# Reading a projection out of PSUM with ScalarE and scaling it with GpSimd, in a scan and feed-forward kernel

## The chip, the cores and the metric

The kernel runs on one core of a Trainium2 chip. The metric is the device time of one execution in microseconds; where several were timed, the median. Engines: TensorE (PE in the profile, with its weight loads as PEld), VectorE (DVE), ScalarE (ACT), GpSimd (POOL) and SyncE (SP), which issues most DMAs here.

## The reference

The input is x of 4 sequences of 512 tokens with 512 channels. A state-space layer comes first, then a feed-forward layer, each with a residual and a layer norm:

```python
xp = einsum('bld,rd->blr', x, x_proj_w)          # 16 columns for dt, 16 for B, 16 for C
dt = softplus(einsum('blr,dr->bld', dt_in, dt_proj_w) + dt_proj_b)
h  = exp(dt * A) * h + dt * B * x                # a recurrence over time, 16 states a channel
y  = sum_n(h * C) + D * x
x2 = layernorm(x + y)
g, u = x2 @ (gate_wq * gate_scale).T, x2 @ (up_wq * up_scale).T
z  = (silu(g) * u) @ (down_wq * down_scale[:, None]).T     # 1792 to 512
out = layernorm(x2 + z)
```

The weights of the feed-forward layer are whole numbers from -128 to 127 with one scale for each output column. `down_scale` therefore multiplies column by column the 512 outputs of the last projection. This product is the one that the change moves.

## The kernel before

The 2048 tokens are cut into 8 units of 256 tokens. A unit has two chunks of 128 tokens (c = 0 and 1). The program goes through rounds r = 0 to 9, each of 16 steps (s = 0 to 15). In round r three units are in work: unit r is scanned, one of the 16 states in each step; unit r-1 goes through the feed-forward layer; unit r-2 is finished (residual, second layer norm, output). Every engine's queue is written out by hand as the same double loop over r and s, so an instruction waits behind all that its engine was given before it.

A step of the scan has this chain. GpSimd forms `dBx` two steps ahead (L684). ScalarE forms the decays in PSUM, four activations a step (`exps`, L498). VectorE runs the recurrence (`scan`, L797). TensorE transposes the result to tokens (`h_to_tok`, L366), one chunk after the other, each only after VectorE has emptied that chunk's bank in the step before. VectorE multiplies by C and adds up in `acc` (`add`, L811, once a chunk). `h_to_tok` of a step stands in TensorE's queue at the next step.

At the turn from one round to the next come, in this order: the last adds of the unit, the moments of the first layer norm on VectorE (L816 to L825), `rstd` and `nmr` on GpSimd (`rstd_1`, L700 and L702), the norm on ScalarE (`norm1`, L536, two chunks), its transposes on TensorE (`x2_to_chan`, L413, at s = 1), the high half on ScalarE (`high_x`, L542), the low half on VectorE (`low_x`, L839). Then the gate and up tiles run on TensorE (L378, from s = 2). In rounds 1 to 5 TensorE also projects a later unit at s = 0 (`project_x`, L386), and ScalarE takes that out at s = 1 (L506, L507, L512) and the raw dt at s = 2 (L520). In rounds 6 and 7 four idle matmuls on zeros stand there instead (L485).

The down projection has two groups of 28 matmuls, one a chunk (L431). They go out in batches at s = 12 to 15 and at s = 0 of the next round: `DOWN_AT = {12: (0, 7), 13: (7, 18), 14: (18, 29), 15: (29, 40), 16: (40, 56)}`. Chunk 0 ends with the tenth matmul of the batch of s = 14, chunk 1 with the last of the batch of s = 0. In the batch of s = 14 the matmuls from number 26 on need the last pair of low halves, which GpSimd makes in its step 14 (`low_h`, L730). VectorE then reads each finished bank and multiplies by the column scale (`scaled`, L860), chunk 0 at s = 15 after the scan, chunk 1 at s = 0 of the next round between two scans. GpSimd adds the residual (`plus_x2`, L720, at s = 1 and 2), and at s = 6 and 7 VectorE and GpSimd make the second norm's moments (`ln2`, L865 to L871; `rstd_2`, L714).

Two banks of PSUM (`psF`) serve in turn all projections and transposes of the feed-forward layer. `emptied` names the semaphore that frees a bank; for a down bank it is `ds_done`. The last unit's two down tiles go through `last_chunk`, which also calls `scaled`.

Of the kernel before, what the change touches and what calls it, by code (L numbers as in the profile page):

```python
# [49 lines left out]
SOFTPLUS_AT.update({(q - 2, 13): q for q in range(3, NU)})  # L50

CONVERT_AT = (0, 1, 2, 3, 6, 7, 8, 9, 10, 11, 12, 14, 15)

PLUS_AT = {1: 0, 2: 1}
LN2_AT = {6: 0, 7: 1}
# [47 lines left out]
def build(nc, x_d, xc_d, A_log, Dw, xproj, dtw, dt_b, wg, gs, wu, us, wd, dscale, identity, out):  # L103
    ctx = ExitStack()
    with ctx:
# [6 lines left out]
        def sems(*names):  # L112
            return [sem(n) for n in names]
# [80 lines left out]
            "ln1_st", "ln1_mv", "ln1_nm", "ln1_rstd", "ln1_nmr", "x2_set", "x2T_ps", "xh_set", "xl_set")  # L194
        gate_ps, up_ps, g_set, silu_set, h_set, up_sb, hq_set, hh_set, hl2_set = sems(
            "gate_ps", "up_ps", "g_set", "silu_set", "h_set", "up_sb", "hq_set", "hh_set", "hl2_set")
        down_ps, ds_done, y_set, ln2_st, ln2_mv, ln2_nm, ln2_rstd, ln2_nmr, out_set = sems(
            "down_ps", "ds_done", "y_set", "ln2_st", "ln2_mv", "ln2_nm", "ln2_rstd", "ln2_nmr", "out_set")
        stage_in = [sem(f"stage_in{i}") for i in range(NST)]

        block = ctx.enter_context(nc.Block())
# [1 line left out]
        def wait(eng, s, value):  # L203
            if value > 0:
                eng.wait_ge(s, value)

        def bank(*use):
            return USE_NO[use] % 2
# [284 lines left out]
        def _(act):  # L493
# [77 lines left out]
            def high_h(q, p):  # L571
                wait(act, down_ps, 2 * q)
                act.wait_ge(*product_done(q, p))
                nc.scalar.copy(hp[:, 0, 2 * p:2 * p + 2, :], hf[:, p]).then_inc(hh_set, 1)  # L574

            def norm2(q, c):
                act.wait_ge(ln2_nmr, 2 * q + c + 1)
                nc.scalar.activation(yb[:, q % 2, c, :], yb[:, q % 2, c, :], ACT.Identity, bias=nmr2[:, c:c + 1],
                                     scale=rstd2[:, c:c + 1]).then_inc(out_set, 1)
# [31 lines left out]
            for r, scans, ffn, ends, setup in rounds():  # L611
                for s in range(NS if r <= NU else 13):
                    j = NS * r + s
                    if r == 1 and s == 4:
                        act.wait_ge(scales_set, 1)
                    if ffn and s == 1:
                        norm1(r - 1)
                    if (r, s - 1) in XP_AT:
                        take_xp(XP_AT[r, s - 1], F[bank("xp", XP_AT[r, s - 1], 0)])
                    if ffn and s == 1:  # L620
                        high_x(r - 1, 0)
                    if (r, s - 1) in XP_AT:
                        take_c(XP_AT[r, s - 1], F[bank("xp", XP_AT[r, s - 1], 0)])
                    if ffn and s == 1:
                        high_x(r - 1, 1)
                    if ffn and scans and s in UPS_AT:
                        ups(r - 1, UPS_AT[s])
                    if ffn and scans and s in GATES_FIRST_AT:
                        gates(r - 1, GATES_FIRST_AT[s], ACT.Identity)
                    if j + 1 < NS * NU:  # L630
                        if s == NS - 1:
                            act.wait_ge(dt_set, 2 * r + 4)
                        exps(j + 1)
                    if ffn and scans and s in GATES_AT:
                        for p in GATES_AT[s]:
                            gates(r - 1, p, ACT.Identity)
                    if r == NU and 3 <= s < 3 + PAIRS:
                        gates(r - 1, s - 3, ACT.Silu)
                    if scans and ffn and s in SILUS_AT:
                        silus(r - 1, SILUS_AT[s])  # L640
                    if ends and s in NORM2_AT:
                        norm2(r - 2, NORM2_AT[s])
                    if ffn and scans and s in CAST_AT:
                        for p in CAST_AT[s]:
                            high_h(r - 1, p)
                    if r == NU and 5 <= s < 5 + PAIRS:
                        high_h(r - 1, s - 5)
                    if (r, s) in DT_AT:
                        take_z(DT_AT[r, s], 0)
                        take_z(DT_AT[r, s], 1)  # L650
                    if (r, s) in SOFTPLUS_AT:
                        softplus(SOFTPLUS_AT[r, s])
                    if r % 2 == 0 and setup and s == 8:
                        first_decay(r + 1)
                    if r == 0 and s in CONVERT_AT:
                        convert(CONVERT_AT.index(s))

        @block.gpsimd
        def _(pool):
# [51 lines left out]
            def rstd_2(q, c):  # L711
# [3 lines left out]
                pool.wait_ge(ln2_rstd, n)  # L715
                nc.gpsimd.tensor_tensor(nmr2[:, c:c + 1], nm2[:, c:c + 1], rstd2[:, c:c + 1], ALU.mult).then_inc(ln2_nmr, 1)

            def plus_x2(q, c):
                pool.wait_ge(ds_done, 2 * q + c + 1)
                nc.gpsimd.tensor_tensor(yb[:, q % 2, c, :], yb[:, q % 2, c, :], acc[:, q % 3, c, :], ALU.add).then_inc(y_set, 1)  # L720

            def product(q, p):
# [27 lines left out]
            for r, scans, ffn, ends, setup in rounds():  # L750
                for s in range(NS if r <= NU else 13):
                    j = NS * r + s
                    if ffn and scans and s == 1:
                        rstd_1(r - 1)
                    if r == NU and s == 1:
                        rstd_1_last(0)
                        rstd_1_last(1)
                    if j + 2 < NS * NU:
                        dBx_of(j + 2)
                    if 1 <= j <= NS * NU and ((j - 1) // NS) % 2 == 0:  # L760
                        keep_last(j - 1)
                    if ffn and r % 2 == 1 and s == 1 and scans:
                        carries(r, 12, 16)
                    if ends and r <= NU and s in PLUS_AT:
                        plus_x2(r - 2, PLUS_AT[s])
                    if ends and s in RSTD2_AT:
                        rstd_2(r - 2, RSTD2_AT[s])
                    if setup and s == 4:
                        scale_x(r + 1)
                    if scans and ffn and s in PRODUCT_AT:  # L770
                        product(r - 1, PRODUCT_AT[s])
                    if ffn and scans and s in LOW_AT:
                        for p in LOW_AT[s]:
                            low_h(r - 1, p)
                    if r == NU and 5 <= s < 5 + PAIRS:
                        low_h(r - 1, s - 5)
                    if setup and s == 5:
                        u_of(r + 1)
                    if setup and s == 6 and r % 2 == 0:
                        first_product(r + 1)  # L780
                    if setup and s == 13 and r % 2 == 0:
                        carries(r + 1, 0, 12)

        @block.vector
        def _(dve):
# [147 lines left out]
            for r, scans, ffn, ends, setup in rounds():  # L933
                for s in range(NS if r <= NU else 13):
                    j = NS * r + s
                    if r == NU and s == 0:
                        for c in range(UC):
                            add(j - 1, c)
                            ln1_stats(r - 1, c)
                            ln1_moments_last(c)  # L940
                    if ffn and scans and s == 0:
                        add(j - 1, 0)
                        add(j - 1, 1)
                        ln1_stats(r - 1, 0)
                        ln1_stats(r - 1, 1)
                        ln1_moments(r - 1)
                    if scans:
                        scan(j)
                    if ffn and scans and s == 15:
                        scaled(r - 1, 0)  # L950
                    if ends and scans and s == 0:
                        scaled(r - 2, 1)
                    if r == NU and s == 0:
                        scaled(r - 2, 1)
                    if r == NU and s == 15:
                        last_chunk(0)
                        last_chunk(1)
                    if 1 <= j < NS * NU and s != 0:
                        add(j - 1, 0)
                        add(j - 1, 1)  # L960
                    if ffn and s == 1:
                        low_x(r - 1, 0)
                        low_x(r - 1, 1)
                    if ffn and scans and s in PAIR_AT:
                        for p in PAIR_AT[s]:
                            pair_h(r - 1, p)
                    if r == NU and 4 <= s < 4 + PAIRS:
                        pair_h(r - 1, s - 4)
                    if ends and r <= NU and s in LN2_AT:
                        ln2(r - 2, LN2_AT[s])  # L970
                    if r == 0 and s == 0:
                        apply_consts()
# [37 lines left out]
```

## Time and profile before

| | us |
|---|---|
| median of 3 runs | 610.84 (610.36 to 610.95) |
| the profiled execution's own time | 610.85 |
| its span, first to last instruction | 609.1 |

Busy in the profiled execution: VectorE 539.2 us (89%), TensorE 512.2 (84%), GpSimd 482.6 (79%), ScalarE 452.7 (74%). The mean granted TensorE clock is 0.927 of full speed. Busy shares are means over the whole span. What matters here are the seven turns of a round at which a down tile is read, and they are read in the timeline. In the timeline a row with a count is a merged run of equal instructions, and the bracket at its end is the time for which the engine sat idle before it, with the instruction that ended the wait. The time outside the span is 1.75 us.

### The profile page before, as it was taken

Reading aid. Unit: us, or ns where it says so; the run is one execution under the profiler, and the core shown is the slowest. Engines: PE = TensorE matmul, PEld = TensorE weight load, DVE = VectorE, ACT = ScalarE, POOL = GpSimd, SP = SyncE. Lnnn points to the kernel's source line nnn. Section 1 sums busy time; section 2 is a strip of 40 time slices with the busy share of each in tenths; the row PEclk is TensorE's granted clock in tenths of the full one; section 3 lists DMA queues with packets and bytes.
Section 4 is the critical chain, followed back from the end, with each engine's and each line's share of the span. In section 5 each row is a group of like instructions: output and inputs, shape, how many; then the busy total and the mean of one; then the engine's idle time right before and its main releaser. Section 6 shows DMA issues by size and latency. Waiting matters only on the chain.

```text
span 609.1 us, 10613 instructions
## 1 busy us (share of the span) xinstructions
PE 512.2 (84%) x3535; PEld 381.8 (63%) x3535; DVE 539.2 (89%) x620; ACT 452.7 (74%) x896; POOL 482.6 (79%) x430
## 2 busy tenths in 40 slices
PE   6646669879897899879897999888997889889995
PEld 4434447754686457754686557764786459755772
DVE  3889899799899999999999998999999999998233
ACT  4798966986689946996689946997599747982341
POOL 2878759797989979897989979798899978892140
PEclk8655678999899998999899897999999999989998
DMA  6979103001221113111221112021111111000000
GB/s 213 377 274 321 42 19 104 28 26 36 71 71 53 34 37 81 50 62 36 71 71 53 35 37 70 18 69 36 36 37 53 34 36 36 26 11 0 1 37 36
DMA packets 22921, 41.71 MB, mean 68 GB/s; under 512 B 3265, under 2 KB 7617, under 8 KB 22866
## 3 DMA queue, kind: packets, MB, share of 16 engines
q1 hardware_dynamic: 21776, 40.85, 20.0%
q8 instruction: 29, 0.48, 0.3%
q10 hardware_dynamic: 1090, 0.17, 0.2%
q14 instruction: 26, 0.21, 0.1%
HBM read 36.68 MB, written 4.33 MB: 67 GB/s over the span
## 4 chain that ended last, share of the span: by engine, by line
ACT 39%; PE 35%; issue 13%; DVE 9%; DMA 2%; POOL 1%; SPq 0%; DVEq 0%; ACTq 0%; POOLq 0%
ACT psE L498 17%; PE psF L378 15%; PE psH L366 8%; PE psF L431 5%; ACT L498 4%; DVE acc L811 4%; ACT sg L552 4%; ACT sg L559 3%; ACT L559 3%; PE psF L386 2%; ACT hp L574 2%; DVE stage L854 2%; DVE h L797 1%; DMA x_chan<-in_x_chan 1%; ACT L526 1%
## 5 line engine op out<-in xcount | busy, mean ns | idle before, releaser
L797 DVE TENSOR_TENSOR_SCAN h<-psE,dBx 128x1024 f32<-128x1024 f32 x128 | 292.2, 2283 | 16.3 <-issue 7.2
L684 POOL TENSOR_TENSOR dBx<-u_chan,Bb 128x1024 f32<-128x1024 f32 x126 | 297.6, 2363 | 5.7 <-DMA Bb<-B_rows 3.8
L498 ACT ACTIVATE psE<-dt_chan,A 128x255 f32<-128x255 f32 x512 | 211.7, 465 | 14.9 <-DVE h L797 14.6
L366 PE MATMUL psH<-ident,h 128*128 128x128 f32 x1024 | 154.5, 292 | 45.9 <-DVE acc L811 40.0
L811 DVE SCALAR_TENSOR_TENSOR acc<-psH,C_tok,acc 128x512 f32<-128x512 f32 x240 | 167.0, 737 | 8.8 <-PE psH L366 8.5
L366 PEld LDWEIGHTS psH<-ident,h 128*128 128x128 f32 x1024 | 122.8, 150 | 77.4 <-DVE h L797 52.6
L378 PE MATMUL psF<-xh,wu 128*128 128x256 f16 x448 | 111.2, 290 | 29.7 <-DVE stage L854 14.3
L378 PE MATMUL psF<-xl,wu 128*128 128x256 f16 x448 | 110.9, 289 | 0.0
L431 PE MATMUL psF<-wd,hp 128*128 128x512 f16 x448 | 103.2, 379 | 0.5
L378 PE MATMUL psF<-xh,wg 128*128 128x256 f16 x448 | 100.5, 273 | 2.8 <-ACT sg L552 2.1
L378 PE MATMUL psF<-xl,wg 128*128 128x256 f16 x448 | 100.4, 272 | 0.0
L730 POOL TENSOR_TENSOR hp<-stage,hp 128x512 f16<-128x512 f32 x56 | 64.2, 1157 | 17.3 <-ACT hp L574 17.3
L378 PEld LDWEIGHTS psF<-xh,wu 128*128 128x128 f16 x448 | 46.3, 103 | 44.3 <-DVE stage L854 16.2
L431 PEld LDWEIGHTS psF<-wd,hp 128*128 128x128 f16 x448 | 43.1, 98 | 47.4 <-POOL hp L730 2.3
L552 ACT ACTIVATE sg<-psF,gs_sb 128x256 f32<-128x256 f32 x112 | 46.2, 465 | 21.3 <-PE psF L378 21.3
L378 PEld LDWEIGHTS psF<-xl,wu 128*128 128x128 f16 x448 | 46.4, 104 | 7.4
L378 PEld LDWEIGHTS psF<-xh,wg 128*128 128x128 f16 x448 | 43.8, 98 | 9.8 <-ACT sg L552 4.0
L378 PEld LDWEIGHTS psF<-xl,wg 128*128 128x128 f16 x448 | 43.8, 98 | 5.0
L854 DVE SCALAR_TENSOR_TENSOR stage<-psF,us_sb,sg 128x256 f32<-128x256 f32 x70 | 30.4, 477 | 18.1 <-PE psF L378 18.1
L536 ACT ACTIVATE acc<-acc,nmr,rstd 128x512 f32<-128x512 f32 x16 | 12.3, 807 | 42.2 <-POOL nmr L702 30.9
L574 ACT CAST hp<-stage 128x512 f16<-128x512 f32 x56 | 33.7, 614 | 6.6 <-DVE stage L854 6.4
L568 ACT ACTIVATE stage<-psF,us_sb 128x256 f32<-128x256 f32 x42 | 17.6, 471 | 23.7 <-PE psF L378 23.7
(106 smaller groups left out, 465.1 us busy)
## 6 DMA issues: line engine op xcount, KB each, us to landing
Bb<-B_rows SPq DMA_DIRECT2D x63, 256.0 KB, 3.2
x_chan<-in_x_chan SPq DMA_DIRECT2D x8, 512.0 KB, 3.8
x_tok<-in_x SPq DMA_DIRECT2D x8, 512.0 KB, 5.1
out_y<-yb SPq DMA_DIRECT2D x16, 256.0 KB, 2.0
stage<-in_wg SPq DMA_DIRECT2D x2, 896.0 KB, 10.0
stage<-in_wu SPq DMA_DIRECT2D x2, 896.0 KB, 9.2
hp<-in_wg SPq DMA_DIRECT2D x2, 896.0 KB, 8.7
hp<-in_wu SPq DMA_DIRECT2D x2, 896.0 KB, 8.9
```

Source lines behind the costliest of these rows:

```text
L366: last = nc.tensor.transpose(H[c][:, k * P:(k + 1) * P], h[:, j % 4, k, c * P:(c + 1) * P], ident[:])
L378: last = nc.tensor.matmul(ps[:, i * TU:(i + 1) * TU], w16[:, k, t * P:(t + 1) * P], part[:, k, :], start=(k == 0 and part is xh), stop=(k ...
L431: last = nc.tensor.matmul(F[bank("down", q, c)][:], hp[:, part, t, c * P:(c + 1) * P], wd16[:, t, :], start=n in (0, 2 * OT), stop=stop)
L498: nc.scalar.activation(E[:, j % 2, k, 1:TU], dt_chan[:, q % 3, k, 1:TU], ACT.Exp, scale=A[:, k, n:n + 1]).then_inc(dA_ready, 1)
L552: nc.scalar.activation(sg[:, t, :], F[f][:, i * TU:(i + 1) * TU], func, scale=gs_sb[:, t:t + 1]).then_inc(g_set, 1)
L559: nc.scalar.activation(both, both, ACT.Silu).then_inc(silu_set, 1)
L574: nc.scalar.copy(hp[:, 0, 2 * p:2 * p + 2, :], hf[:, p]).then_inc(hh_set, 1)
L684: nc.gpsimd.tensor_tensor(dBx[:, j % 4], u_chan[:, q % 2], Bb[:, j // 2 % 4, j % 2:j % 2 + 1, :].to_broadcast([P, KC, TU]), ALU.mult).then ...
L730: nc.gpsimd.tensor_tensor(hp[:, 1, 2 * p:2 * p + 2, :], hf[:, p], hp[:, 0, 2 * p:2 * p + 2, :], ALU.subtract).then_inc(hl2_set, 1)
L797: nc.vector.tensor_tensor_scan(h[:, j % 4].rearrange("p k t -> p (k t)"), E[:, j % 2].rearrange("p k t -> p (k t)"), dBx[:, j % 4].rearran ...
L811: nc.vector.scalar_tensor_tensor(acc[:, q % 3, c, :], H[c][:], C_tok[:, q % 3, c, n:n + 1], prior, ALU.mult, ALU.add).then_inc(acc_done, 1)
L854: nc.vector.scalar_tensor_tensor(hf[:, p, i, :], F[f][:, i * TU:(i + 1) * TU], us_sb[:, t:t + 1], sg[:, t, :], ALU.mult, ALU.mult).then_in ...
```

## The change

For units 0 to 6 the instruction `scaled` of VectorE is replaced by two. ScalarE copies the bank to `yb` in SBUF (`copy_down`, which now signals `ds_done`), chunk 0 at s = 15 and chunk 1 at s = 0 of the next round, each behind the exps of that step. GpSimd multiplies `yb` in place by `ds_bc` (`scale_down`), chunk 0 at s = 0 and chunk 1 at s = 1, ahead of `plus_x2`, which now waits for that product. The last unit keeps `scaled`.

```diff
+DOWN_COPY_AT = {15: 0, 16: 1}
+DOWN_SCALE_AT = {16: 0, 17: 1}
...
+            def copy_down(q, c):
+                act.wait_ge(down_ps, 2 * q + c + 1)
+                wait(act, out_done[2 * (q % 2) + c], 16 * (q // 2))
+                nc.scalar.copy(yb[:, q % 2, c, :], F[bank("down", q, c)][:]).then_inc(ds_done, 1)
...
+                    if ffn and scans and s in DOWN_COPY_AT:
+                        copy_down(r - 1, DOWN_COPY_AT[s])
+                    if ends and r <= NU and s + NS in DOWN_COPY_AT:
+                        copy_down(r - 2, DOWN_COPY_AT[s + NS])
                     if ends and s in NORM2_AT:
                         norm2(r - 2, NORM2_AT[s])
...
+            def scale_down(q, c):
+                pool.wait_ge(ds_done, 2 * q + c + 1)
+                pool.wait_ge(scales_set, 1)
+                nc.gpsimd.tensor_tensor(yb[:, q % 2, c, :], yb[:, q % 2, c, :], ds_bc[:], ALU.mult).then_inc(y_mul, 1)
+
             def plus_x2(q, c):
-                pool.wait_ge(ds_done, 2 * q + c + 1)
+                pool.wait_ge(y_mul, 2 * q + c + 1)
...
                         carries(r, 12, 16)
+                    if ends and r <= NU and s + NS in DOWN_SCALE_AT:
+                        scale_down(r - 2, DOWN_SCALE_AT[s + NS])
                     if ends and r <= NU and s in PLUS_AT:
                         plus_x2(r - 2, PLUS_AT[s])
...
                     if scans:
                         scan(j)
-                    if ffn and scans and s == 15:
-                        scaled(r - 1, 0)
-                    if ends and scans and s == 0:
-                        scaled(r - 2, 1)
-                    if r == NU and s == 0:
-                        scaled(r - 2, 1)
```

## Rows read from the trace of the kernel before

**Rows 1.** Busy time by stretch: unit 1's first scaled tile to unit 2's; round 6, `rstd_1` to last `low_h`.

```profile
core 0: us, PE busy (x) PEld busy (x) DVE busy (x) ACT busy (x) POOL busy (x), PEclk, DMA share, GB/s
215.16:283.98 68.82, 60.58 (x435) 44.73 (x434) 65.73 (x75) 55.14 (x111) 61.90 (x53) 0.98 0.18 55
...
428.13:485.55 57.42, 49.99 (x390) 40.15 (x388) 57.19 (x61) 46.77 (x97) 56.96 (x52) 1.00 0.14 42
```

**Rows 2.** Timeline of DVE at the turn to round 3.

```profile
215.16 0.67 DVE L860 TENSOR_TENSOR yb<-psF,ds_bc 128x512 f32<-128x512 f32 x1
215.74 1.40 DVE L811 SCALAR_TENSOR_TENSOR acc<-psH,C_tok,acc 128x512 f32<-128x512 f32 x2
...
222.60 0.67 DVE L860 TENSOR_TENSOR yb<-psF,ds_bc 128x512 f32<-128x512 f32 x1
```

**Rows 3.** Timeline of PE at the same turn.

```profile
213.66 2.54 PE L431 MATMUL psF<-wd,hp 128*128 128x512 f16 x11
216.63 1.29 PE L366 MATMUL psH<-ident,h 128*128 128x128 f32 x8 [0.43 <-DVE acc L811]
...
224.09 0.60 PE L413 MATMUL psF<-ident,acc 128*128 128x128 f32 x4
```

**Rows 4.** The chain that ended last, over the same turn (start, us, what).

```profile
217.92 3.45 PE psF L431 x16
221.37 1.86 PE psF L386 x8
...
226.76 1.90 ACT psE L498 x5
```

**Rows 5.** Timeline of PE, from step 14 of round 6 to the turn.

```profile
483.69 2.77 PE L431 MATMUL psF<-wd,hp 128*128 128x512 f16 x11
486.30 1.06 PE L366 MATMUL psH<-ident,h 128*128 128x128 f32 x8
487.19 2.54 PE L431 MATMUL psF<-wd,hp 128*128 128x512 f16 x11
490.16 1.29 PE L366 MATMUL psH<-ident,h 128*128 128x128 f32 x8 [0.43 <-DVE acc L811]
```

**Rows 6.** Groups by line: count, busy us and mean ns, idle before and its releaser.

```profile
L720 POOL TENSOR_TENSOR yb<-yb,acc 128x512 f32<-128x512 f32 x14 | 17.7, 1270 | 0.0
...
L860 DVE TENSOR_TENSOR yb<-psF,ds_bc 128x512 f32<-128x512 f32 x16 | 10.7, 671 | 8.9 <-PE psF L431 8.9
...
L520 ACT COPY dt_chan<-psF 128x512 f32<-128x512 f32 x14 | 7.3, 575 | 0.0
```

**Rows 7.** Timeline of ACT at the turn to round 3.

```profile
215.28 1.67 ACT L498 ACTIVATE psE<-dt_chan,A 128x255 f32<-128x255 f32 x4 [1.58 <-DVE h L797]
221.57 1.52 ACT L536 ACTIVATE acc<-acc,nmr,rstd 128x512 f32<-128x512 f32 x2 [4.62 <-POOL nmr L702]
```

**Rows 8.** Timeline of DVE and of ACT at the turn to round 8.

```profile
560.89 0.69 DVE L860 TENSOR_TENSOR yb<-psF,ds_bc 128x512 f32<-128x512 f32 x1 [0.31 <-PE psF L431]
...
561.51 0.81 ACT L536 ACTIVATE acc<-acc,nmr,rstd 128x512 f32<-128x512 f32 x1 [1.04 <-POOL nmr L709]
```

**Rows 9.** Timeline of POOL in round 3.

```profile
220.54 0.72 POOL L700 TENSOR_TENSOR rstd<-ve,neg_half 128x2 f32<-128x2 f32 x1 [2.91 <-DVE nm L825]
...
248.50 0.55 POOL L714 TENSOR_TENSOR rstd<-ve,neg_half 128x1 f32<-128x1 f32 x1 [1.52 <-DVE nm L871]
...
250.33 1.27 POOL L725 TENSOR_TENSOR stage<-stage,sg 128x512 f32<-128x512 f32 x1 [1.01 <-ACT sg L559]
```

**Rows 10.** Timeline of POOL, step 14 of round 6.

```profile
484.43 1.15 POOL L730 TENSOR_TENSOR hp<-stage,hp 128x512 f16<-128x512 f32 x1
```

**Rows 11.** Timeline of DVE, step 3 of rounds 2, 3, 4 and 5.

```profile
166.63 1.41 DVE L811 SCALAR_TENSOR_TENSOR acc<-psH,C_tok,acc 128x512 f32<-128x512 f32 x2 [1.22 <-PE psH L366]
...
235.45 1.41 DVE L811 SCALAR_TENSOR_TENSOR acc<-psH,C_tok,acc 128x512 f32<-128x512 f32 x2 [1.17 <-PE psH L366]
...
304.00 1.41 DVE L811 SCALAR_TENSOR_TENSOR acc<-psH,C_tok,acc 128x512 f32<-128x512 f32 x2 [0.89 <-PE psH L366]
...
374.22 1.41 DVE L811 SCALAR_TENSOR_TENSOR acc<-psH,C_tok,acc 128x512 f32<-128x512 f32 x2 [2.29 <-PE psH L366]
```

More of the change, by code:

```diff
@@ L196, in build @@
             "gate_ps", "up_ps", "g_set", "silu_set", "h_set", "up_sb", "hq_set", "hh_set", "hl2_set")
-        down_ps, ds_done, y_set, ln2_st, ln2_mv, ln2_nm, ln2_rstd, ln2_nmr, out_set = sems(
-            "down_ps", "ds_done", "y_set", "ln2_st", "ln2_mv", "ln2_nm", "ln2_rstd", "ln2_nmr", "out_set")
+        down_ps, ds_done, y_mul, y_set, ln2_st, ln2_mv, ln2_nm, ln2_rstd, ln2_nmr, out_set = sems(
+            "down_ps", "ds_done", "y_mul", "y_set", "ln2_st", "ln2_mv", "ln2_nm", "ln2_rstd", "ln2_nmr", "out_set")
         stage_in = [sem(f"stage_in{i}") for i in range(NST)]
```

## The prediction

> **What bounds the kernel now.** I read first the busy times by stretch. From the turn to round 3 to the next VectorE works 65.73 of 68.82 us; in round 6 it works 57.19 of 57.42, and GpSimd 56.96 of the same [rows 1]. So VectorE is nearly the bound, with some 3 us a round in the early rounds where something else ends last, and in round 6 GpSimd is level with it. Busy shares don't say which 0.6 us counts, so I then read the timeline of each engine at the turn of a round, beside the chain that ended last, and last the round in which GpSimd has no idle time.
>
> At the turn to round 3 VectorE ends the last scan and runs the scaled tile of chunk 0 at 215.16; the next instruction starts 0.58 us later, at 215.74 [rows 2]. That is the add whose end frees the bank for the unit's last transposes: TensorE sat idle for 0.43 us before them and was released by this add [rows 3]. From there the chain runs over TensorE (16 down matmuls from 217.92 to 221.37, the projection, transposes) and ScalarE to the exps at 226.76 [rows 4]. The second scaled tile, at 222.60 [rows 2], lies beside this chain.
>
> **What is removed.** Chunk 0, seven times, at 0.58 us from its start to the next (its duration, 0.67, overlaps the next) [rows 2]. Do the last transposes move by all of it? The add now releases TensorE at 216.63 - 0.58 = 216.05 [rows 3]. TensorE's batch of 11 from 213.66 has 2.54 us to its modelled end, but a following group starts some 0.16 before such an end: 483.69 + 2.77 is 486.46, and the row after it starts at 486.30 [rows 5]. So TensorE is free at 216.04 [rows 3]. Both limits agree; the transposes move by 0.58.
>
> Chunk 1 is worth 0.58 of VectorE too. In rounds 2 to 5 it lies beside the chain: the scan of step 2 needs the exps of 226.76 [rows 4], and these move only with the transposes. I count 0. In rounds 6 and 7 no projection stands on the chain, and VectorE in round 6 has 0.23 us of idle time in 57 [rows 1]: there it counts 0.58.
>
> **What ScalarE gets.** A copy of 128x512 from PSUM to SBUF is in the trace: 575 ns [rows 6]. Chunk 0 at step 15: the tile is ready within step 14's batch, which lies before 213.66 [rows 3], and ScalarE sits idle from 213.70 to the exps at 215.28 [rows 7]. The copy fits with 1.0 us to spare and costs nothing; without that idle time it would delay exps that VectorE needs a step later.
>
> Chunk 1 at step 0 is different, for it stands ahead of `norm1` and waits for TensorE's last down matmul. This ended at 221.37 [rows 4], so now at 220.79; the copy then holds ScalarE for 0.5 to 0.6. `norm1`, at 221.57 before [rows 7], would go to 220.99 and has to wait until about 221.35. Queued behind it are the take-outs of the projection, which can come at 223.23 - 0.58 = 222.65 [rows 4] and are held to 222.8 or so by the pair of norms (1.52 us [rows 7]); TensorE uses them only behind its transposes of the normed tile, at 224.09 - 0.58 = 223.51 [rows 3]. The first chunk's norm is ready by 222.2. So the delay of 0.36 is covered by 1.3 us, and I count 0. The bank comes free no later than before.
>
> At the turn to round 8 that cover is gone. No projection follows, VectorE waits for the last down matmul until 560.89, and the second `norm1` at 561.51 leads to the last unit's gate and up tiles [rows 8]. Now: the matmul is done at 560.89 - 0.58 = 560.31, the copy holds ScalarE to 560.8, the first `norm1` takes 0.71 from start to start (the pair takes 1.52 [rows 7], one alone 0.81 [rows 8]), and the second starts at 561.5, where it started before. The 0.58 of that turn is lost: 0.
>
> **What GpSimd gets.** A sum of this size over two SBUF operands takes it 1270 ns (`plus_x2`), against 671 on VectorE for the product taken away [rows 6]. I cost `scale_down` at 1.27. Chunk 0 comes at step 0, in the 2.91 us for which GpSimd waits for the moments [rows 9]: 0. Chunk 1 comes at step 1, ahead of `plus_x2` and of the next `dBx`, and makes all that follows 1.27 late. In rounds 2 to 5 this is taken up at steps 6 and 7, where GpSimd waits 1.52 for the second norm's moments and 1.01 for the silu [rows 9], together 2.53; until then `dBx` is two steps ahead of its scans. 0.
>
> In round 6 there is nothing to take it up: 56.96 us busy of 57.42 from `rstd_1` to the last `low_h` [rows 1]. That `low_h` ends at 485.58 [rows 10], and the down batch from 483.69 takes 2.77 rather than 2.54 because of it [rows 5]. GpSimd starts the round 0.58 earlier, with the turn, does 1.27 more and can take up between 0 and 0.46: its last `low_h` comes 0.23 to 0.69 later than before, where VectorE would be 1.16 earlier. I take the middle, 0.45. TensorE is then ready for the turn to round 7 at 487.19 + 2.54 - 0.16 + 0.45 = 490.02, where VectorE let it start at 490.16 before [rows 5]: 0.14 gained over the two turns, not 1.16 + 0.58. In round 7 chunk 1's 0.58 counts again, as GpSimd has no later unit to prepare there.
>
> The Trainium skill ("GPSIMD Engine Reference", 4.1 Engine selection) sends elementwise work on a tile to VectorE and calls GpSimd about twice as slow for two inputs. On that the rows agree, 1270 against 671 [rows 6]. By that rule the change is a loss wherever GpSimd's time counts, which is the GpSimd rival below.
>
> **The sum.** Rounds 2 to 5: 4 x 0.58 = 2.32. Turns to 6 and 7: 0.14 + 0.58 = 0.72. Turn to 8: 0. Together 3.04 us. The profiled execution took 610.85 with a span of 609.1, and the median of the runs is 610.84, so no correction: 610.85 - 3.04 = 607.8.
>
> **What I can't price.** In step 3 of rounds 2 to 5 VectorE waits for transposes that stand behind the first gate and up tiles: 1.22, 1.17, 0.89 and 2.29 us, 5.57 in all [rows 11]. The same tiles stand there in each of these rounds, so the spread is TensorE's pace. All four could come out like the best (3.56, a gain of 2.0) or like the worst (9.16, a loss of 3.6). No row ties them to what is changed, so I take them as unchanged and keep a part of both ends.
>
> **The rivals.**
> *GpSimd doesn't hold round 6.* If the 1.27 is taken up after all, both chunks count in rounds 6 and 7: 2.32 + 4 x 0.58 = 4.64, which gives 606.2. For it: `dBx` is ahead of the scans. Against it: the last `low_h` is on TensorE's path already [rows 5].
> *ScalarE's copy takes the place of the wait.* If in rounds 2 to 5 the copy of chunk 1 holds `norm1` so long that TensorE waits for it, these four turns go the way of the turn to round 8, and 0.72 is left: 610.1. It decides from a copy that ends 1.3 us later than I reckon.
> *GpSimd becomes the bound in every round, and the kernel slower.* Place: the last `low_h` of rounds 2 to 6. Price: 1.27 - 0.58 - 0.23 = 0.46 a round (the middle again), so 5 x 0.46 = 2.3, less the 0.58 of round 7: 1.7 later, 612.6. It decides from an added work beyond `rstd_1` of more than 2.53 a round, twice the cost that I take, or if the waits at steps 6 and 7 shrink by half because VectorE and ScalarE come to them earlier than GpSimd does.
> *TensorE's pace eats it.* Step 3's waits at 8 to 9.16 us in place of 5.57 give 610.2 to 611.4.
>
> **How the numbers follow.** My forecast 0.50 (its own range 606.9 to 608.7); round 6 not held 0.15; the copy 0.10; GpSimd everywhere 0.10; TensorE's pace 0.15, a part of it milder than the figures above. A timing of this kernel can tell about 0.2%, 1.2 us: faster is below 609.6, slower above 612.1. Faster gets the first two and 0.09 of the last, 0.74; same gets the copy's, the rest of the last and a little of GpSimd's, 0.18; slower 0.08. The range that leaves out 2 in 10 goes from 605.7 (round 6 not held, with a little of the better end of step 3) to 610.1.
>
> **What the profile after would show.** VectorE without the scaled rows but two; TensorE's last transposes at the turns to rounds 3 to 6 without idle time before them, and the turn 0.58 earlier each round; ScalarE's copy directly after the last down matmul and `norm1` directly behind it; GpSimd's wait before `rstd_2` in rounds 2 to 5 down from 1.5 to about 0.3; in round 6 a wait of TensorE for the last `low_h` of some 2 us. Rounds 2 to 5 shorter by less than 0.4 each with TensorE waiting for `norm1`, or a wait of VectorE for `dBx`, would show me wrong.

## The result and the profile after

| | before | after |
|---|---|---|
| median, us | 610.71 (6 runs) | 606.51 (6 runs, 605.3 to 607.75) |
| the profiled execution's own time, us | 610.85 | 606.13 |
| its span, us | 609.1 | 604.0 |
| mean granted TensorE clock | 0.927 | 0.936 |

The ratio is 0.9932, with a 95% interval of 0.992 to 0.9944. The change gains 4.2 us. 3.04 were forecast, so the sign and the range are right and the gain is 1.2 us larger than its sum.

The busy time of each engine, from the page after:

```profile
PE 505.8 (84%) x3535; PEld 379.0 (63%) x3535; DVE 531.6 (88%) x606; ACT 459.5 (76%) x910; POOL 499.6 (83%) x444
```

VectorE's busy time fell by 7.6 us with fourteen of its sixteen scaled tiles gone, ScalarE's rose by 6.8 and GpSimd's by 17.0. None of these figures is the gain. That is read at the turns. The timeline of VectorE at the turn to round 3, after:

```profile
213.78 1.38 DVE L830 SCALAR_TENSOR_TENSOR acc<-psH,C_tok,acc 128x512 f32<-128x512 f32 x2
215.31 1.41 DVE L830 SCALAR_TENSOR_TENSOR acc<-psH,C_tok,acc 128x512 f32<-128x512 f32 x2 [0.15 <-PE psH L369]
216.64 1.28 DVE L835 BATCH_NORM_STATS2 st<-acc 128x6 f32<-128x512 f32 x2
...
233.53 1.41 DVE L830 SCALAR_TENSOR_TENSOR acc<-psH,C_tok,acc 128x512 f32<-128x512 f32 x2 [1.22 <-PE psH L369]
```

No scaled tile stands ahead of the first pair of adds any more [rows 2]. The timeline of TensorE at the same turn:

```profile
212.27 2.54 PE L434 MATMUL psF<-wd,hp 128*128 128x512 f16 x11
214.65 1.29 PE L369 MATMUL psH<-ident,h 128*128 128x128 f32 x8
215.77 3.62 PE L434 MATMUL psF<-wd,hp 128*128 128x512 f16 x16
...
222.10 0.60 PE L416 MATMUL psF<-ident,acc 128*128 128x128 f32 x4
...
228.59 0.28 PE L381 MATMUL psF<-xh,wu 128*128 128x256 f16 x1 [1.61 <-ACT dt_chan L523]
...
229.60 0.42 PE L381 MATMUL psF<-xl,wu 128*128 128x256 f16 x1
```

The last transposes, which waited 0.43 us for the add [rows 3], start without a bracket, 2.38 us after the batch of 11 (2.97 before). ScalarE at this turn and, in the last two rows, at the turn to round 8:

```profile
212.25 0.57 ACT L582 COPY yb<-psF 128x512 f32<-128x512 f32 x1
213.89 1.67 ACT L501 ACTIVATE psE<-dt_chan,A 128x255 f32<-128x255 f32 x4 [1.06 <-DVE h L816]
219.42 0.59 ACT L582 COPY yb<-psF 128x512 f32<-128x512 f32 x1 [3.86 <-PE psF L434]
219.90 1.52 ACT L539 ACTIVATE acc<-acc,nmr,rstd 128x512 f32<-128x512 f32 x2
...
222.80 0.60 ACT L545 ACTIVATE xh<-psF 128x512 f16<-128x512 f32 x1 [0.82 <-PE psF L416]
...
555.25 0.59 ACT L582 COPY yb<-psF 128x512 f32<-128x512 f32 x1 [7.71 <-PE psF L434]
555.74 1.52 ACT L539 ACTIVATE acc<-acc,nmr,rstd 128x512 f32<-128x512 f32 x2
```

Chunk 0's copy lies in idle time, with 1.06 us of it left. Chunk 1's copy comes directly behind the last down matmul, and `norm1` directly behind the copy. GpSimd in round 3:

```profile
216.23 1.27 POOL L733 TENSOR_TENSOR yb<-yb,ds_bc 128x512 f32<-128x512 f32 x1
218.55 0.72 POOL L712 TENSOR_TENSOR rstd<-ve,neg_half 128x2 f32<-128x2 f32 x1 [1.05 <-DVE nm L844]
...
222.28 1.26 POOL L733 TENSOR_TENSOR yb<-yb,ds_bc 128x512 f32<-128x512 f32 x1
...
246.58 0.55 POOL L726 TENSOR_TENSOR rstd<-ve,neg_half 128x1 f32<-128x1 f32 x1 [0.35 <-DVE nm L890]
```

Chunk 0's product took its place out of the 2.91 us wait for the moments, and chunk 1's took the wait before `rstd_2` from 1.52 to 0.35 [rows 9]; in rounds 2, 4 and 5 it is 0.89, 0.89 and 0.38. In round 6 TensorE now waits inside the batch of step 14, for the last `low_h`:

```profile
478.37 1.89 PE L434 MATMUL psF<-wd,hp 128*128 128x512 f16 x8
481.85 0.82 PE L434 MATMUL psF<-wd,hp 128*128 128x512 f16 x3 [1.60 <-POOL hp L747]
```

**Where the time came from.** The start of the first moments instruction after a unit's last add (`BATCH_NORM_STATS2` on `acc`, as the row at 216.64) marks the turn in every trace. The table cuts each span there; its columns add up to the span. The first column, up to the turn to round 2, holds much code that the change doesn't touch and differs by 0.4 and 0.7 us between two profiles of one kernel (148.36 after, 149.06 in e1), so I read the others.

| us | to the turn to 2 | turn 2 to 6 | 6 to 7 | 7 to 8 | 8 to the end |
|---|---|---|---|---|---|
| before | 149.74 | 276.47 | 65.95 | 65.41 | 51.53 |
| before, second profile | 149.37 | 276.61 | 66.08 | 65.40 | 51.44 |
| after | 148.36 | 273.12 | 66.24 | 64.21 | 52.07 |
| forecast of the difference | -0.58 | -2.32 | +0.44 | -1.16 | +0.58 |
| measured difference, first profiles | -1.38 | -3.35 | +0.29 | -1.20 | +0.54 |

The forecast row is the prediction's sum put on these cuts: 0.58 of chunk 0 at each of seven turns, chunk 1's 0.58 at the end of round 7, the GpSimd loss in round 6, the copy's 0.58 behind the turn to 8. Three columns agree to 0.15. The second is 1.0 too small: single rounds there went from 68.88, 68.82, 68.83 and 69.94 to 68.28, 68.29, 68.27 and 68.28. Three of them gained 0.53 to 0.60, as forecast, and the last one 1.66. A single round says less than that looks: against the second profile of before (68.59, 70.10, 69.16 and 68.76) the gains are 0.31, 1.81, 0.89 and 0.48, again with one round far above the forecast.

### The profile page after: what moved, and what is told of

Its sections match the earlier page's. It is cut to its first block and busy times, and to the rows that moved or that the text cites. A ratio compares the mean times of both kernels' runs of the same rounds, so it can differ in the third digit from the quotient of the medians.

```text
span 604.0 us, 10641 instructions
## 1 busy us (share of the span) xinstructions
PE 505.8 (84%) x3535; PEld 379.0 (63%) x3535; DVE 531.6 (88%) x606; ACT 459.5 (76%) x910; POOL 499.6 (83%) x444
## 5 line engine op out<-in xcount | busy, mean ns | idle before, releaser
L369 PE MATMUL psH<-ident,h 128*128 128x128 f32 x1024 | 152.2, 289 | 43.4 <-DVE acc L830 37.5
L381 PE MATMUL psF<-xh,wu 128*128 128x256 f16 x448 | 108.9, 286 | 31.7 <-DVE stage L873 14.2
L381 PE MATMUL psF<-xl,wu 128*128 128x256 f16 x448 | 109.1, 286 | 0.0
L582 ACT COPY yb<-psF 128x512 f32<-128x512 f32 x14 | 8.2, 582 | 35.5 <-PE psF L434 35.5
```

Of the source, the lines that this page charges most:

```text
L369: last = nc.tensor.transpose(H[c][:, k * P:(k + 1) * P], h[:, j % 4, k, c * P:(c + 1) * P], ident[:])
L381: last = nc.tensor.matmul(ps[:, i * TU:(i + 1) * TU], w16[:, k, t * P:(t + 1) * P], part[:, k, :], start=(k == 0 and part is xh), stop=(k ...
```

## The experiments

The theories: A, my steps stand, and the excess is TensorE's pace in step 3. B, GpSimd's or ScalarE's added work holds more than I reckoned and something else paid for it. C, the excess is chunk 1's own gain in rounds 2 to 5, which I had counted as nothing. For e2 to e4, e10 and e11 a list `MOVED` says which tiles (unit, chunk) go the new way, and the others keep `scaled` at its old place; the copies then signal a semaphore of their own. Ratios stand against the kernel before on the same chip: 610.68 us for e1 to e4, 611.61 for e5 to e8, 611.02 for e9 to e12.

### e1, the changed kernel again

No edit.

> The changed kernel once more, for a second profile and a time beside the next three. My sum says 3.0 us less than before; the first timing gave 4.2 less. Theory P (the excess of 1.2 us is TensorE's pace in step 3 of rounds 2 to 5 and the start, which differ from execution to execution): the turns repeat (0.58 a turn up to round 6, 0.3 lost from the turn to 6 to the turn to 7, 1.2 gained to the turn to 8, 0.5 lost after it), while the four waits in step 3, 4.90 us in the first profile after and 5.57 before, come out otherwise. Theory C (the excess belongs to the change, because VectorE without chunk 1 is less in the way there): the four waits are again near 1.22 each.

606.77 us, 0.993 (0.9913 to 0.9946). Turn 2 to 6 is 273.11, 6 to 7 is 66.29, 7 to 8 is 64.38, the end 52.06: the four later columns repeat to 0.17, and the excess repeats with them. The four waits of step 3 are 1.22 or 1.23 again, so the excess belongs to the kernel and is not the chance of one execution (the expectation's theory P). Whether it is chunk 1's, as the expectation's theory C had it, e3 says.

### e2, chunk 0 alone

```diff
+MOVED = tuple((q, 0) for q in range(NU - 1))
```

> Only chunk 0 of units 0 to 6 goes over ScalarE and GpSimd; chunk 1 stays on VectorE. By my steps 7 turns x 0.58 = 4.1 us less than before: GpSimd's part of chunk 0 lies in its wait for the moments, round 6 has no longer GpSimd queue, and no copy stands ahead of norm1. TensorE's wait in step 14 of round 6 is 0.5 us or less. Theory C: less than 4.1, for the excess is chunk 1's.

604.91 us, 0.990 (0.9883 to 0.9917). Half of the change gains 5.8 us, where my steps gave 4.1. By the medians this is more than all of the change gains; the two intervals just overlap (e1's begins at 0.9913). Turn 6 to 7 is 65.34 (-0.61 against before), the end 51.46 (no loss). Turn 2 to 6 is 271.03; its first round took 66.62 and the others 68.05 to 68.30. TensorE's timeline in round 2 of this kernel shows what is different in that first round:

```profile
160.83 0.28 PE L391 MATMUL psF<-xh,wu 128*128 128x256 f16 x1 [1.12 <-ACT dt_chan L533]
...
163.35 0.27 PE L391 MATMUL psF<-xl,wu 128*128 128x256 f16 x1
163.46 1.04 PE L379 MATMUL psH<-ident,h 128*128 128x128 f32 x8
```

All 24 matmuls of the first tiles take 0.27 us. In the kernel after, from 229.60 on, 15 of these 24 take 0.42. The windows of the kernel after over that stretch (the second number is the length, PEclk the granted clock):

```profile
core 0: us, PE busy (x) PEld busy (x) DVE busy (x) ACT busy (x) POOL busy (x), PEclk, DMA share, GB/s
...
226.98:228.59 1.61, 0.00 (x0) 0.00 (x1) 1.61 (x1) 1.61 (x5) 1.53 (x4) 1.00 0.00 0
228.59:229.60 1.01, 1.01 (x9) 0.90 (x10) 1.01 (x3) 0.42 (x1) 1.01 (x2) 0.98 0.00 0
229.60:232.60 3.00, 3.00 (x17) 2.07 (x15) 2.71 (x2) 1.20 (x4) 2.92 (x3) 0.50 0.13 42
```

TensorE idles for 1.61 us at full clock, runs the tiles for 1.0 at full clock, and then the granted clock is 0.50 (1.2 GHz) for 3 us. The transposes behind these tiles are late by that, and VectorE's add of step 3 waits for them, 1.22 us. In round 2 of e2 there is neither the low stretch nor the wait, and the round is some 1.5 shorter.

### e3, chunk 1 alone

```diff
+MOVED = tuple((q, 1) for q in range(NU - 1))
```

> Only chunk 1 goes over ScalarE and GpSimd. By my steps: rounds 2 to 5 nothing; GpSimd's last low_h of round 6 comes 0.8 to 1.3 later, so the turn to round 7 0.2 to 0.7 later; 0.58 gained from there to the turn to round 8; 0.58 lost there to the copy ahead of norm1. Together 0.2 to 0.7 us more than before, about 611.1. Theory C: rounds 2 to 5 give about 1.2 us, so about 0.7 less than before.

610.68 us, 0.9998 (0.9988 to 1.0008). Turn 2 to 6 is 276.36, against 276.47 and 276.61 before; 6 to 7 is +0.31, 7 to 8 is -0.61, the end +0.53. Chunk 1 gives nothing in rounds 2 to 5, as I had counted, and the rest cancels. Theory C falls.

### e4, all but chunk 1 of units 4 and 6

These are the two places where my sum has GpSimd's queue or ScalarE's copy eat the gain: round 6 and the turn to round 8.

```diff
+MOVED = tuple((q, c) for q in range(NU - 1) for c in (0, 1) if (q, c) not in ((4, 1), (NU - 2, 1)))
```

> As the change, but chunk 1 of unit 4 (the turn to round 6) and of unit 6 (the turn to round 8) stay on VectorE. By my steps: 4 x 0.58 in rounds 2 to 5, 0.58 at the turns to 6, 7 and 8 each, 0.58 for chunk 1 at the turn to 7: 8 x 0.58 = 4.6 us less than before and 1.6 less than the changed kernel. If GpSimd's queue of round 6 is not what holds the turn to round 7, it is 0.6 less than the changed kernel there and no more.

603.94 us, 0.9883 (0.9865 to 0.9902), an interval clear of e1's. Turn 6 to 7 is 65.34 in place of 66.29, the end 51.50 in place of 52.06, the other two as in e1. TensorE in round 6 of this kernel runs its batch of step 14 unbroken, as before [rows 5]:

```profile
479.33 2.77 PE L444 MATMUL psF<-wd,hp 128*128 128x512 f16 x11
481.94 1.05 PE L379 MATMUL psH<-ident,h 128*128 128x128 f32 x8
```

So moving these two tiles costs 0.95 and 0.56 us. The medians of e1 and e4 differ by 2.8, the later columns of their profiles by 1.7; the rest I can't place.

### e5, more work for TensorE ahead of the tiles

The changed kernel, with half of the raw dt's matmuls issued twice for units 3 and later. The output stays the same. The rival here was that TensorE's idle time ahead of the tiles brings the low clock.

```diff
-for i in (0, 1):
+for i in (0, 1) * (1 + p * (q > 2)):
```

> The changed kernel, with TensorE's two matmuls of the second raw-dt tile given twice in rounds 1 to 5 (they write the same values). They fill about 0.9 of the 1.6 us for which TensorE sits idle ahead of the first up tile. The theory now: what the sum missed is the granted clock of the tiles behind this idle time, which is at its lower level for 15 matmuls a round after the change and for 12 to 24 before it. If the idle time is what brings the lower level there, fewer or none of these matmuls run at it, the four waits of 1.22 in step 3 shrink, and the kernel gains 1 to 5 us on the changed one. Rival: the lower level comes whatever TensorE did just before; then no change, or up to 1 us more where the two matmuls delay the take-out of raw dt.

606.77 us, 0.9926 (0.991 to 0.9943), and every later column within 0.2 of e1's. TensorE in round 2 of this kernel:

```profile
157.10 2.85 PE L415 MATMUL psF<-dtin,dtw_sb 17*128 17x256 f32 x12
160.70 0.28 PE L391 MATMUL psF<-xh,wu 128*128 128x256 f16 x1 [0.75 <-ACT dt_chan L533]
...
161.98 0.42 PE L391 MATMUL psF<-xl,wu 128*128 128x256 f16 x1
```

The idle time is 0.75 us in place of 1.6, and 13 or 14 of the 24 matmuls still run at the low level. The rival's "no change" came out. The length of the idle time alone doesn't set the low stretch; nor does e2 say so, where round 2 had 1.12 us of idle time and no low matmul.

### e6 and e7, one and two more products on GpSimd

The changed kernel, with products into an unused buffer ahead of chunk 1's. This prices the GpSimd rival, which I had decide from 2.53 us of added work a round.

```diff
+        spare = sb("spare", [P, 2, D])
...
+                for i in range(1 * c):
+                    nc.gpsimd.tensor_tensor(spare[:, i], yb[:, q % 2, c, :], ds_bc[:], ALU.mult)
```

(e7 has `range(2 * c)`.)

> The changed kernel, with GpSimd's product of chunk 1 done twice (the first into a spare tile): 1.27 us more of GpSimd a round behind rstd_1. My sum: rounds 2 to 5 have 2.53 of waits, 1.27 used, so 1.26 is left and they don't change; round 6 has none, so the turn to round 7 is 1.2 later; round 7 has room. Together 1.2 us more than the changed kernel. Rival (GpSimd holds every round): 1.2 a round in rounds 2 to 6, 6 us more.

> The same with three products: 2.54 us more of GpSimd a round. My sum: in rounds 2 to 5 this is 1.28 beyond what the waits take up, so each of them ends up to 1.3 later, and round 6 2.5 later: 6 to 7.7 us more than the changed kernel, which is slower than before. If the waits of steps 6 and 7 are not the whole reserve (dBx runs two steps ahead), less.

e6: 608.25 us, 0.9954 (0.9936 to 0.9971). Turn 2 to 6 is 273.13, unchanged, and 6 to 7 is 67.45, up by 1.2: in round 6 the further product counts nearly whole, as the step says. GpSimd in round 3 of e6 has used up what it had:

```profile
248.95 0.55 POOL L737 TENSOR_TENSOR rstd<-ve,neg_half 128x1 f32<-128x1 f32 x1
249.57 0.19 POOL L739 TENSOR_TENSOR nmr<-nm,rstd 128x1 f32<-128x1 f32 x1
249.96 1.27 POOL L755 TENSOR_TENSOR stage<-stage,sg 128x512 f32<-128x512 f32 x1 [0.20 <-ACT sg L573]
```

No wait is left before `rstd_2`, and 0.20 of the 1.01 before the silu's product. e7: 613.43 us, 1.0033 (1.0019 to 1.0047), slower than before. Now turn 2 to 6 is 275.39, 0.57 a round longer than after, and 6 to 7 is 68.73, 2.5 longer. The 2.5 is as expected; the 0.57 is less than half of the 1.3 at most that I had put on each of the other rounds. The rival is real, and its bound lies between 2.54 and 3.81 us of added work, as I had put it. The change itself adds 1.27, half of the lower figure.

### e8, three copies on ScalarE ahead of `norm1`

The changed kernel, with two more copies of the chunk 1 tile ahead of its own.

```diff
+                for i in range(2 * c):
+                    nc.scalar.copy(spare[:, i], F[bank("down", q, c)][:])
```

> The changed kernel, with ScalarE's copy of chunk 1 done three times (two into spare tiles): norm1 comes 1.0 us later at each turn. My steps: rounds 2 to 5 have 1.3 us of cover before TensorE's transposes and don't change; at the turns to 6 and 7 there is a little less cover, so 0 to 0.5 each; at the turn to 8 none, so 1.0. Together 1 to 2 us more than the changed kernel. Rival (the copy has taken the place of the wait at every turn): 1.0 at each of seven turns, 7 us more.

607.34 us, 0.9938 (0.9921 to 0.9956). Turn 2 to 6 is 272.83, 7 to 8 is 64.50, 0.1 to 0.3 longer than in the two profiles of the changed kernel, and the end 52.98, 0.9 longer than after. ScalarE at the turn to round 3 of this kernel:

```profile
219.22 1.07 ACT L594 COPY spare<-psF 128x512 f32<-128x512 f32 x2 [3.86 <-PE psF L445]
220.18 0.60 ACT L595 COPY yb<-psF 128x512 f32<-128x512 f32 x1
220.66 1.54 ACT L550 ACTIVATE acc<-acc,nmr,rstd 128x512 f32<-128x512 f32 x2
...
222.60 0.60 ACT L556 ACTIVATE xh<-psF 128x512 f16<-128x512 f32 x1
```

`norm1` is 0.96 us later behind the last down matmul and none of rounds 2 to 5 is longer for it: `high_x` at its end, which had 0.82 us of idle time before it in the kernel after, has none. The cover in these rounds is shown to hold for one more microsecond, and its absence at the turn to round 8 is shown by the 0.9.

### e9, the kernel before again

No edit.

> The kernel before once more, for a second profile. If the part that my sum missed belongs to the two kernels, round 5 takes 69.9 us from moments to moments again (a wait of 2.3 in step 3, all 24 first tiles at the lower clock level) and rounds 2 to 4 take 68.8 each. If it is chance, the 2.3 is elsewhere or nowhere.

610.84 us, one run. VectorE in step 3 of its rounds 2 to 5:

```profile
165.96 1.41 DVE L811 SCALAR_TENSOR_TENSOR acc<-psH,C_tok,acc 128x512 f32<-128x512 f32 x2 [0.93 <-PE psH L366]
...
236.06 1.41 DVE L811 SCALAR_TENSOR_TENSOR acc<-psH,C_tok,acc 128x512 f32<-128x512 f32 x2 [2.44 <-PE psH L366]
...
304.95 1.41 DVE L811 SCALAR_TENSOR_TENSOR acc<-psH,C_tok,acc 128x512 f32<-128x512 f32 x2 [1.22 <-PE psH L366]
...
373.99 1.41 DVE L811 SCALAR_TENSOR_TENSOR acc<-psH,C_tok,acc 128x512 f32<-128x512 f32 x2 [1.11 <-PE psH L366]
```

The long wait is there again, but in round 3 and not in round 5 [rows 11]. In both cases it is the round in which all 24 matmuls of the first tiles run at the low level, 0.42 us each, where the other rounds have 12 to 15. By the expectation this is chance, and the round in which it comes may be. But one such round stands in each of the three profiles of a kernel with chunk 0 on VectorE (before, e9 and e3), so I take it as a matter of the kernel. In the profiles of e1, e4, e5 and e10, all with chunk 0 moved, 13 to 16 of the 24 are low in each of these rounds, and the wait is 1.2.

The windows of the kernel before, with the columns of those above, show where its low stretch lies:

```profile
161.70:162.22 0.52, 0.52 (x5) 0.47 (x6) 0.52 (x2) 0.41 (x1) 0.52 (x1) 1.00 0.00 0
298.77:299.38 0.61, 0.00 (x0) 0.00 (x0) 0.61 (x1) 0.61 (x3) 0.61 (x1) 0.50 0.00 0
367.05:368.20 1.15, 0.05 (x1) 0.00 (x0) 1.15 (x1) 1.15 (x4) 1.15 (x1) 0.50 0.00 0
368.22:373.85 5.63, 5.63 (x27) 4.22 (x28) 3.71 (x4) 2.35 (x7) 5.47 (x5) 0.50 0.41 139
```

In round 2 it begins 0.53 us behind the first tile (161.70), in rounds 3, 4 and 5 it begins 0.08, 0.63 and 1.19 us ahead of it, within or just before TensorE's 1.12 us of idle time, and in round 5 it then lasts over all 24 matmuls. In rounds 2 to 5 its beginnings are 68.27 us apart. The rounds take 68.8, so the tiles come some 0.55 later against it each time. In the kernel after they are 68.27 apart too, and the rounds take 68.28: there the low stretch keeps its place. e7 moves chunk 0 but has rounds of 68.7 to 69.1, and there the stretch slides again, from 0.99 us behind the first tile in round 2 to 0.51 ahead of it in round 5. So it fits the profiles that the length of the round decides how the stretch moves against the tiles, and with it whether a fully low round can come. Why the stretches come 68.27 apart they don't show.

### e10, e11 and e12: the tiles that pay, and the raw dt taken out earlier

e10 moves chunk 0 and of chunk 1 only unit 5, the one place where chunk 1 counts. e11 is e10 and e12 the changed kernel, both with ScalarE taking out the raw dt ahead of the exps of its step, not behind `high_h`, in every round but the first.

```diff
+MOVED = tuple((q, 0) for q in range(NU - 1)) + ((5, 1),)
...
+                    if (r, s) in DT_AT and r > 0:
+                        take_z(DT_AT[r, s], 0)
+                        take_z(DT_AT[r, s], 1)
                     if j + 1 < NS * NU:
...
-                    if (r, s) in DT_AT:
+                    if (r, s) in DT_AT and r == 0:
                         take_z(DT_AT[r, s], 0)
                         take_z(DT_AT[r, s], 1)
```

> Chunk 0 of units 0 to 6 and chunk 1 of unit 5 alone go over ScalarE and GpSimd: only the tiles that my steps count. By the sum as for the version with two kept: 8 x 0.58 = 4.6 us less than before, so 604 to 606; the moved chunk 1 of units 0 to 3, which this leaves out, was worth nothing. Rival: chunk 1 in rounds 2 to 5 is worth something, and this is slower than the version with two kept (603.9).

> The same, and ScalarE takes the two raw-dt tiles out ahead of the exps of step 2 in rounds 1 to 5, instead of behind them. TensorE's first up tile waits for this take-out, so it starts about 1.5 us earlier. If step 3's waits of 0.9 to 2.3 us come from how late and how slowly these tiles run, most of them go: 0.8 to 1.6 a round, 4 to 7 us less than without. Rival: the tiles start earlier but more of them run at the lower level, or the exps of step 2, now 1.05 later, hold VectorE: 1 us less or none.

> The changed kernel with the same earlier take-out. Its rounds 2 to 5 have 1.26 us of GpSimd's waits left. If VectorE gains more than that a round, GpSimd holds these rounds too: less is gained than by the version that moves only chunk 0 and the one chunk 1, 3 to 5 us on the changed kernel. Rival: GpSimd's reserve is enough, and both gain the same.

e10: 605.09 us, 0.9898 (0.988 to 0.9916). Turn 2 to 6 is 273.14, as in e4, which moves chunk 1 of units 0 to 3 as well: those four tiles are worth nothing. Turn 7 to 8 is 64.20, 0.60 shorter than in e2, which doesn't move unit 5's chunk 1. The better prospect than e4 didn't come; the two can't be told apart by their intervals.

e11: 595.12 us, 0.9741 (0.9724 to 0.9757), and e12: 596.88 us, 0.9771 (0.9754 to 0.9788). e12 gains some 10 us on the changed kernel, where I had expected 3 to 5: GpSimd doesn't hold its rounds, as the rival had it. e11 beats both kernels, by 15.9 us and by about 11. Turn 2 to 6 is 265.12 and 265.45, against 273.14 and 273.12 without the early dt. TensorE at the turn to round 3 of e11, and then ScalarE:

```profile
221.17 1.99 PE L415 MATMUL psF<-dtin,dtw_sb 17*128 17x256 f32 x8
223.10 0.28 PE L391 MATMUL psF<-xh,wu 128*128 128x256 f16 x1
```

```profile
222.34 0.58 ACT L533 COPY dt_chan<-psF 128x512 f32<-128x512 f32 x1 [0.22 <-PE psF L415]
...
223.68 1.67 ACT L511 ACTIVATE psE<-dt_chan,A 128x255 f32<-128x255 f32 x4
```

The bank comes free in time and the tiles follow the dt matmuls without idle time. In both kernels VectorE waits for no transposes in step 3 of any round. In seven of their eight rounds 2 to 5 all 24 matmuls of the first tiles take 0.27 us; those of e12 take 66.24 to 66.46 us, those of e11 65.86 to 66.01. Rounds 2, 3 and 5 of e12 are 0.3 to 0.6 longer than those of e11. A wait of VectorE at step 2, which is for the exps in e12, is 0.3 of it, as its timelines in round 3 of e11 and then of e12 show:

```profile
222.20 2.29 DVE L829 TENSOR_TENSOR_SCAN h<-psE,dBx 128x1024 f32<-128x1024 f32 x1 [0.54 <-POOL dBx L715]
```

```profile
221.88 2.29 DVE L829 TENSOR_TENSOR_SCAN h<-psE,dBx 128x1024 f32<-128x1024 f32 x1 [0.84 <-ACT psE L511]
```

The eighth, round 4 of e11, has 15 low ones and takes 67.26. There GpSimd waits for the silu of the late gate, its next `dBx` comes late, and VectorE waits 0.93 us for that. GpSimd and VectorE in round 4 of e11:

```profile
308.92 1.27 POOL L755 TENSOR_TENSOR stage<-stage,sg 128x512 f32<-128x512 f32 x1 [0.98 <-ACT sg L572]
```

```profile
312.57 2.29 DVE L829 TENSOR_TENSOR_SCAN h<-psE,dBx 128x1024 f32<-128x1024 f32 x1 [0.93 <-POOL dBx L709]
```

The low stretch has not gone. In five of the other seven rounds it lies elsewhere, later in the round, as in round 2 of e12 (columns as in the windows above):

```profile
192.60:196.00 3.40, 3.40 (x19) 2.91 (x18) 3.31 (x6) 3.39 (x7) 3.40 (x3) 0.50 0.22 77
```

There it costs little: rounds 2, 3 and 5 of e12 have it and take 66.30 to 66.46, round 4 has none and takes 66.24. The mean granted clock of e11 is 0.934, as in e10. A round of e11 whose first tiles run at full clock is thus 2.3 us shorter than one of e10 (68.28), and the round with the low stretch in them 1.0 shorter. Round 2 of e2, at full clock without the earlier take-out, took 66.62, so some 1.7 of the 2.3 go with the clock and 0.6 with the earlier start. The gain of 10 us is above the 4 to 7 that I had expected: I had priced the four waits of step 3, and the rounds gained more than these waits, the first round some 3 us too.

## Why the prediction was right, and where its size was off

**Chunk 0's 0.58 a turn.** Right. The add released TensorE sooner, the last transposes lost their idle time, and three of the four rounds between the turns to 2 and 6 gained 0.53 to 0.60. e3 without chunk 0 gains nothing there. Round 1 says it more cleanly, for there the profiles with and without a low stretch in the first tiles can be set apart: with it 68.23 before and 67.64 after, without it 66.57 (e9) and 65.97 (e1), 0.59 and 0.60 less.

**Chunk 1 at nothing in rounds 2 to 5, and at 0.58 in round 7.** Right: e3, and e10 against e4 for the first; 7 to 8 gained 0.61 with chunk 1 alone.

**ScalarE.** Right. The copy takes 582 ns, 7 more than the row it was costed by. Ahead of `norm1` it is covered in rounds 2 to 6 (e8), all but 0.1 to 0.3 us in round 7, and not at the turn to 8, where it took back 0.54.

**GpSimd.** Right, and nearly in size. The wait before `rstd_2` was to shrink to about 0.3 and is 0.35 to 0.89; TensorE was to wait some 2 us in round 6 and waits 1.60. Round 6 was forecast at +0.44 and measured +0.29. The product takes 1272 ns. The Trainium skill ("GPSIMD Engine Reference", 4.1 Engine selection) gives such work to VectorE, and the durations bear it out, 1272 against 671. What decides here is another thing, whether the engine was waiting: seven products of chunk 0 cost nothing (e2), and chunk 1's in round 6 costs 0.95 (e4).

**The step that was off is what I couldn't price: "No row ties them to what is changed, so I take them as unchanged".** The term for the waits of step 3 was set to nothing, and there is a gain of about 1.0 us: turn 2 to 6 gained 3.35 to 3.49 against 2.32. In the first profile it sits in the round of the longest wait, 2.29 us, which became 1.22. The four waits together fell by less, from 5.57 to 4.90, for round 4's grew from 0.89 to 1.23; its round is no longer for that, and the profiles don't say why. I had named this wait and its cause, TensorE's pace, and had set a bound on the gain (2.0) that holds. Two profiles of one kernel would have told me that one round in four runs its first tiles wholly at the low level, so that 5.57 us is what this kernel pays and not an accident of one round.

**What stays open.** Why the low stretch falls where it does. Idle time ahead of the tiles may have a part in it, since seven of the eight rounds of e11 and e12 without it have no low matmul in the first tiles. It isn't all: round 2 of e2 had 1.12 us of it and no low matmul, round 4 of e11 had none and 15. Every profile of a kernel that moves chunk 0 is without a fully low round, and the length of the round fits that (e9). That the new round is as long as the stretches are apart, 68.28 against 68.27, was no part of the forecast, and whether it is luck or the one follows the other was not tested. The first column also varies between executions, and 1.1 us of the difference between e1 and e4 has no place.

## What to carry to other kernels

Where an engine hands work to another, ask for each place whether the receiver is waiting there: the same 1.27 us product was free at seven turns and cost 0.95 us in the round in which the receiver was full, and leaving out the two tiles that cost more than they gave took the gain from 3.9 to 6.7 us by the medians. A stall whose length varies between rounds of equal work is itself a term to be priced, and a second profile of the unchanged kernel says whether it belongs to the kernel or to the execution. The wait beside the one removed can be the larger: taking out the raw dt earlier gave 10 us where the change gave 4.2.

## What the runs showed of the hardware

In each of rounds 2 to 5 of the kernel after, TensorE's granted clock fell to 0.50 (1.2 GHz). It stood at 1.00 through 1.61 us of idle time and for 1.0 us of the matmuls behind it, and was 0.50 over the next 3 us of them. That place isn't fixed: in e1, the same kernel, it fell 0.1 us behind the first of these matmuls, and in rounds 3 and 4 of the kernel before within the idle time. The Trainium skill ("TensorE: Matmul & The Clock Gate", What's actually happening) has the clock at one of two rates by how busy the engine has been of late. The two levels agree (0.27 and 0.42 us a matmul, 1.00 and 0.50 granted). e5, with half of the idle time and nearly as long a low stretch, and the two rounds named above show that the idle time right ahead isn't enough to foretell it.

What a low stretch costs depends on where it lies. In the first tiles, whose transposes VectorE waits for, it made round 1 longer by 1.66 us before (68.23 against 66.57) and by 1.67 after (67.64 against 65.97); later in a round of e12 it cost 0.2 us at most.
